# A convolution-attention and mixture-of-experts block on one core: eight slots per image regrouped into four stages, with parts of the layer norms moved

## What was changed

An iteration has four stages in place of eight slots. In a stage TensorE makes two hidden products, then the small products of that stage, then a whole pair's second product (four matmuls into both banks of `ps_y`, now one buffer of 1,024 columns), which VectorE weights in one instruction of 128x1024. Small products with the same shape of tile stand beside each other. The pipeline is one iteration deeper at the front and one at the end, and both output transposes use the bank `za`. In the layer norms the division of the sum by 64 moves from VectorE to GpSimd, the scale of the squares goes into ScalarE's Square, and epsilon is a 65th column of the squares that the sum takes along, so that VectorE's instructions for mean and variance go away. The diff, with the lines of the old order left out where new ones replace them:

```diff
@@ -32,14 +32,15 @@
 CHUNK = 512
 CHUNKS = TOKENS // CHUNK
 SLOTS = EXPERTS
-LAG = 4
+STAGES = SLOTS // 2
 LN1_EPS, LN2_EPS = 1e-6, 1e-5
+ROOT_CH = 8.0
 BIG = 3.0e38
 ROUTE_STEPS, SOFT_STEPS = 15, 2
 
 
 KEEP_START, KEEP_SHORT, KEEP_QK, KEEP_SOFTMAX = 16, 3, 7, 8
-ADDS = SLOTS - CHUNKS
+ADDS = CHUNKS * (EPAIRS - 1)
 X_LOADS = ((0, 1), (1, 2), (2, 4), (4, IMAGES))
 HALF_TILES = TILES // CHUNKS
 
...
@@ -67,20 +68,20 @@
     return slot // 2 + EPAIRS * (slot % 2)
 
 
-def second_product(slot, base, offset):
-
-    return Img(base, offset - (slot < LAG)), (slot - LAG) % SLOTS
+def second_product(stage, base, offset):
+
+    return Img(base, offset - (stage == 0)), (stage - 1) % STAGES
 
 
 def iterations(eng, body):
 
-    first, last = 2, IMAGES - 4
-    for it in range(-4, first):
+    first, last = 2, IMAGES - 6
+    for it in range(-5, first):
         body(0, it)
     with eng.Fori(first // 2, last // 2) as base:
         for step in range(2):
             body(base, step)
-    for it in range(last, IMAGES + 1):
+    for it in range(last, IMAGES + 2):
         body(0, it)
 
 
...
-        sq = [sb(f"sq{n}", [P, TILES, CH]) for n in (1, 2)]
+        sq = [sb(f"sq{n}", [P, TILES, CH + 1]) for n in (1, 2)]
...
-        gy = sb("gy", [P, 2, CHUNK])
+        gy = sb("gy", [P, 2, TOKENS])
...
-        ps_y = pb("ps_y", [P, 2, CHUNK])
+        ps_y = pb("ps_y", [P, TOKENS])
-        halves_bank = (zb, za)
...
-                c, y = Img(base, off), Img(base, off - 1)
+                b, y = Img(base, off + 1), Img(base, off - 2)
...
@@ -293,6 +295,8 @@
 
             def center(n, img):
                 pool.wait_ge(const_ready, CONSTANTS)
+                wait(pool, sums_ready[n], img.m + 1)
+                pool.tensor_tensor(mean[n][:, :], s_sum[n][:, :], one_over_ch[:, :], ALU.mult).then_inc(ln_mean[n], 1)
                 wait(pool, ln_mean[n], img.m + 1)
                 wait(pool, sq_ready[n], img.m)
                 wait(pool, xn_ready[n], img.m)
@@ -301,46 +305,51 @@
                                    ALU.subtract).then_inc(xc_ready[n], 1)
 
             def inverse_root(n, img):
-                wait(pool, ln_var[n], img.m + 1)
+                wait(pool, sqs_ready[n], img.m + 1)
                 wait(pool, xn_ready[n], img.m)
-                pool.tensor_tensor(rstd[n][:, :], var[n][:, :], minus_half[:, :], ALU.pow).then_inc(rstd_ready[n], 1)
+                pool.tensor_tensor(rstd[n][:, :], s_sq[n][:, :], minus_half[:, :], ALU.pow).then_inc(rstd_ready[n], 1)
 
             def body(base, off):
+                n, a, s, z = (Img(base, off + d) for d in (5, 4, 3, 2))
+                for stage in range(STAGES):
+                    if stage == 1 and a.exists():
+                        wait(pool, rstd_ready[0], a.m + 1)
+                        wait(pool, z_done, a.m - 1)
+                        pool.tensor_tensor(xn1[a.par][:, :, :], xc[0][:, :, :],
                                            rstd[0][:, :].unsqueeze(2).to_broadcast([P, TILES, CH]),
                                            ALU.mult).then_inc(xn_ready[0], 1)
+                    if stage == 2 and z.exists():
+                        center(1, z)
+                    if stage == 2 and n.exists():
+                        center(0, n)
+                    if stage == 2 and s.exists():
+                        wait(pool, soft_step, SOFT_STEPS * s.m + 2)
+                        wait(pool, pt_ready, s.m)
                         pool.tensor_tensor(probs[:, :, :], sc_exp[:, :, :],
                                            sc_inv[:, :].unsqueeze(2).to_broadcast([P, TILES, WIDTH]),
                                            ALU.mult).then_inc(probs_ready, 1)
+                    if stage == 2 and z.exists():
+                        inverse_root(1, z)
+
+
+                    c, pair = Img(base, off - (stage < 2)), (stage - 2) % STAGES
+                    if c.exists() and pair > 0:
+                        wait(pool, y_weighted, EPAIRS * c.m + pair + 1)
+                        for half in range(CHUNKS):
+                            at = slice(half * CHUNK, (half + 1) * CHUNK)
+                            wait(pool, gy_added, ADDS * c.m + CHUNKS * (pair - 1) + half - 1)
+                            pool.tensor_tensor(acc[c.par][:, at], acc[c.par][:, at], gy[:, pair % 2, at], ALU.add)\
+                                .then_inc(gy_added, 1)
+
+
+                    if stage == 0 and a.exists():
+                        inverse_root(0, a)
+                    if stage == 3 and n.exists():
+                        pool.wait_ge(const_ready, CONSTANTS)
+                        wait(pool, xc_ready[0], n.m + 1)
+                        pool.tensor_tensor(resid[:, n.m, :, :], resid[:, n.m, :, :],
+                                           bv_all[:, :].unsqueeze(1).to_broadcast([P, TILES, CH]),
+                                           ALU.add).then_inc(x_biased, 1)
             iterations(pool, body)
 
         @block.scalar
...
@@ -352,29 +361,49 @@
             def square(n, img):
                 wait(act, xc_ready[n], img.m + 1)
                 wait(act, sqs_ready[n], img.m)
-                nc.scalar.activation(sq[n][:, :, :], xc[n][:, :, :], ACT.Square).then_inc(sq_ready[n], 1)
+                nc.scalar.activation(sq[n][:, :, 0:CH], xc[n][:, :, :], ACT.Square, scale=1.0 / ROOT_CH).then_inc(sq_ready[n], 1)
 
             def body(base, off):
+                n, a, s, z, b, c = (Img(base, off + d) for d in (5, 4, 3, 2, 1, 0))
+
+                def hidden(slot):
+                    e = expert_of(slot)
+                    if c.fixed and c.m == 0 and slot == 0:
+                        act.wait_ge(b1_loaded, 16)
+                    wait(act, mm1_done, SLOTS * c.m + slot + 1)
+                    nc.scalar.activation(h[:, slot, :], ps_h[:, slot % 2, :], ACT.Gelu, bias=b1_col[:, e:e + 1])\
+                      .then_inc(h_ready, 1)
+
+                for stage in range(STAGES):
+                    if c.exists():
+                        hidden(2 * stage)
+                    if stage == 2 and z.exists():
+                        square(1, z)
+                    if stage == 3 and n.exists():
+                        square(0, n)
+                    if c.exists():
+                        hidden(2 * stage + 1)
+                    if stage == 0 and b.exists():
+                        wait(act, mm1_done, SLOTS * (b.m - 1))
+                        wait(act, x2_done, b.m + 1)
+                        nc.scalar.copy(x2t[b.par][:, :], zb[:, :]).then_inc(x2t_ready, 1)
+                    if stage == 0 and z.exists():
+                        wait(act, z_done, z.m + 1)
+                        wait(act, o_done, z.m)
+                        nc.scalar.copy(z_t[:, :, :], za[:, :]).then_inc(z_ready, 1)
+                    if stage == 1 and s.exists():
+                        wait(act, soft_shifted, s.m + 1)
+                        wait(act, probs_ready, s.m)
+                        nc.scalar.activation(sc_exp[:, :, :], sc_sh[:, :, :], ACT.Exp).then_inc(soft_exp, 1)
+                    if stage == 1 and b.exists():
+                        wait(act, route_step, ROUTE_STEPS * b.m + 3)
+                        wait(act, cw_ready, b.m)
+                        nc.scalar.activation(lg_exp[:, :, :], lg[:, :, :], ACT.Exp).then_inc(gate_exp, 1)
+                    if stage == 2 and a.exists():
                         wait(act, t_done, a.m + 1)
                         wait(act, qk_done, a.m)
                         nc.scalar.copy(xt[:, :, :], zb[:, :]).then_inc(xt_ready, 1)
+                    if stage == 3 and a.exists():
                         wait(act, qk_done, a.m + 1)
                         wait(act, s_done, a.m)
                         if a.fixed and a.m == 0:
...
@@ -413,24 +428,13 @@
 
 
             def norm_sum(n, img):
+                wait(dve, ln_mean[n], img.m)
                 nc.vector.reduce_sum(s_sum[n][:, :], resid[:, img.m, :, :], AX.X).then_inc(sums_ready[n], 1)
 
-            def norm_mean(n, img):
-                wait(dve, sums_ready[n], img.m + 1)
-                wait(dve, xc_ready[n], img.m)
-                nc.vector.tensor_scalar(mean[n][:, :], s_sum[n][:, :], 1.0 / CH, None, ALU.mult)\
-                  .then_inc(ln_mean[n], 1)
-
             def norm_squares(n, img):
+                wait(dve, rstd_ready[n], img.m)
                 wait(dve, sq_ready[n], img.m + 1)
                 nc.vector.reduce_sum(s_sq[n][:, :], sq[n][:, :, :], AX.X).then_inc(sqs_ready[n], 1)
-
-            def norm_var(n, img, eps):
-                wait(dve, sqs_ready[n], img.m + 1)
-                wait(dve, rstd_ready[n], img.m)
-                nc.vector.tensor_scalar(var[n][:, :], s_sq[n][:, :], 1.0 / CH, eps, ALU.mult, ALU.add)\
-                  .then_inc(ln_var[n], 1)
-
 
             def score_max(img):
                 wait(dve, s_done, img.m + 1)
...
```

(205 more changed lines are left out.)

274 lines of the change are left out of this document (22 added, 252 removed).

## The computation

```python
# x: (16, 32, 32, 64) f32
def _L0_conv_ref(inputs, Wq, bq, Wk, bk, Wv, bv):
    q = jnp.einsum('bhwc,cd->bhwd', inputs, Wq) + bq      # 64 -> 8
    k = jnp.einsum('bhwc,cd->bhwd', inputs, Wk) + bk      # 64 -> 8
    v = jnp.einsum('bhwc,cd->bhwd', inputs, Wv) + bv      # 64 -> 64
    scores = jnp.einsum('bhwd,bhvd->bhwv', q, k)          # within a row of 32
    attn = jax.nn.softmax(scores, axis=-1)
    return jnp.einsum('bhwv,bhvc->bhwc', attn, v)

def _L0_ffn_ref(x, gate_w, gate_b, W1, b1, W2, b2):       # 8 experts, hidden 128
    logits = xf @ gate_w + gate_b
    probs = jax.nn.softmax(logits, axis=-1)
    top2_vals, top2_idx = jax.lax.top_k(probs, 2)
    cw = jnp.zeros((N, Ee)).at[jnp.arange(N)[:, None], top2_idx].add(top2_vals)
    def step(acc, params):
        w1, bb1, w2, bb2, we = params
        h = jax.nn.gelu(xf @ w1 + bb1, approximate=False)
        y = h @ w2 + bb2
        return (acc + we[:, None] * y, None)
    out, _ = jax.lax.scan(step, jnp.zeros_like(xf), (W1, b1, W2, b2, cw.T))
    return out

x = x + _L0_conv_ref(_ln_c(x), ...)     # layer norm over 64 channels, eps 1e-6
t = x.reshape(16, 1024, 64)
t = t + _L0_ffn_ref(_ln_t(t), ...)      # layer norm over 64 channels, eps 1e-5
```

## Where the time went without the edit

| what | value |
| --- | --- |
| median of 3 runs | 425.03 us (424.93 to 426.43) |
| the profiled execution | 425.07 us, its span 423.0 us |
| mean granted TensorE clock | 0.992 of full speed |
| DVE (VectorE) busy | 319.3 us, 75% of the span |
| ACT (ScalarE) busy | 265.9 us, 63% |
| POOL (GpSimd) busy | 256.4 us, 61% |
| PE's share of the chain that ended last | 78% |
| gelu on ACT, 128x1024 | 128 times, 1115 ns each |
| weighting on DVE, 128x512 | 128 times, 745 ns (`gy`), 747 ns (`acc`) |
| addition on POOL, 128x512 | 96 times, 1276 ns |
| power on POOL, 128x8 | 32 times, 1644 ns |
| mean on DVE, 128x8 | 32 times, 658 ns |

### Its profile

One profiled execution on the slowest core, in us unless ns is written; L12 is line 12 of the kernel. 1 busy time (PEld: TensorE's weight loads), 2 busy tenths in 40 slices (PEclk: granted clock), 3 DMA queues, 4 the chain that ended last, 5 costly groups with the idle time before them and its releaser, 6 DMA issues.

```text
span 423.0 us, 9361 instructions
## 1 busy us (share of the span) xinstructions
PE 400.7 (95%) x2992; PEld 171.8 (41%) x2992; DVE 319.3 (75%) x768; ACT 265.9 (63%) x320; POOL 256.4 (61%) x231
## 2 busy tenths in 40 slices
PE   5778899999999999999999999999999999999994
PEld 5657453434334343434334343434334442423221
DVE  2266859798888889798888889798888768575544
ACT  1344568677666848687666848677666847574740
POOL 7655554856657583856657583856657544552535
PEclk9999999999999999999999999999999999999998
DMA  5990080718054351817063351817063452718362
GB/s 121 178 183 2 7 198 12 191 29 186 16 139 91 99 128 31 196 26 189 11 148 78 92 134 30 196 26 184 15 152 74 101 128 58 170 43 183 85 143 50
DMA packets 43942, 43.64 MB, mean 103 GB/s; under 512 B 31632, under 2 KB 35728, under 8 KB 43920
## 3 DMA queue, kind: packets, MB, share of 16 engines
q1 hardware_dynamic: 42736, 43.06, 44.9%
q10 hardware_dynamic: 1184, 0.30, 0.3%
HBM read 38.62 MB, written 4.72 MB: 102 GB/s over the span
## 4 chain that ended last, share of the span: by engine, by line
PE 78%; DVE 8%; issue 7%; POOL 4%; ACT 1%; DMA 1%; POOLq 0%; DVEq 0%
PE ps_h L649 28%; PE ps_y L649 25%; PE za L649 11%; PE zb L649 6%; PE za L664 2%; PE zb L690 2%; PE zb L664 2%; DVE probs_t L564 2%; PE zb L679 1%; POOL rstd L306 1%; DMA resid<-in_x 1%; POOL acc L342 1%; DVE cw L529 1%; POOL xn L326 1%; POOL xc L299 1%
## 5 line engine op out<-in xcount | busy, mean ns | idle before, releaser
L371 ACT ACTIVATE h<-ps_h,b_col 128x1024 f32<-128x1024 f32 x128 | 142.2, 1115 | 83.7 <-PE ps_h L649 83.2
L342 POOL TENSOR_TENSOR acc<-acc,gy 128x512 f32<-128x512 f32 x96 | 122.2, 1276 | 114.5 <-DVE gy L639 114.1
L649 PE MATMUL ps_h<-x2t,w_sb 64*128 64x512 f32 x512 | 144.9, 644 | 0.0
L649 PE MATMUL ps_y<-h,w_sb 128*64 128x512 f32 x512 | 137.0, 614 | 0.4 <-DVE gy L639 0.3
L639 DVE SCALAR_TENSOR_TENSOR gy<-ps_y,b_col,cw_all 128x512 f32<-128x512 f32 x96 | 71.5, 745 | 23.8 <-PE ps_y L649 20.1
L649 PEld LDWEIGHTS ps_h<-x2t,w_sb 64*128 64x128 f32 x512 | 38.9, 185 | 64.8 <-issue 50.5
L306 POOL TENSOR_TENSOR rstd<-var,minus_half 128x8 f32<-128x8 f32 x32 | 52.6, 1644 | 9.0 <-DVE var L431 8.6
L649 PEld LDWEIGHTS ps_y<-h,w_sb 128*64 128x64 f32 x512 | 26.2, 135 | 59.3 <-DVE acc L639 22.0
L299 POOL TENSOR_TENSOR xc<-resid,mean 128x512 f32<-128x512 f32 x32 | 33.4, 1045 | 19.9 <-DVE mean L421 16.2
L639 DVE SCALAR_TENSOR_TENSOR acc<-ps_y,b_col,cw_all 128x512 f32<-128x512 f32 x32 | 23.9, 747 | 22.3 <-PE ps_y L649 22.0
L355 ACT ACTIVATE sq<-xc 128x512 f32<-128x512 f32 x32 | 20.1, 628 | 20.7 <-POOL xc L299 20.6
(11 more groups left out here) (71 smaller groups left out, 467.2 us busy)
## 6 DMA issues: line engine op xcount, KB each, us to landing
cw_all<-cw_rows SPq DMA_DIRECT2D x128, 256.0 KB, 5.3
out<-resid SPq DMA_DIRECT2D x15, 256.0 KB, 2.6
cw_rows<-cw_t SPq DMA_DIRECT2D x64, 8.0 KB, 1.4
w_sb<-in_L_ffn_W SPq DMA_DIRECT2D x3, 256.0 KB, 5.0
resid<-in_x SPq DMA_DIRECT2D x1, 512.0 KB, 4.4
resid<-in_x SPq DMA_DIRECT2D x1, 256.0 KB, 4.2
resid<-in_x ACTq DMA_DIRECT2D x1, 256.0 KB, 4.6
out<-resid SPq DMA_DIRECT2D x2, 128.0 KB, 2.0
```

The lines of the kernel that those rows point to most:

```text
L342: pool.tensor_tensor(acc[c.par][:, at], acc[c.par][:, at], gy[:, event % 2, :], ALU.add)\
L371: nc.scalar.activation(h[:, slot, :], ps_h[:, slot % 2, :], ACT.Gelu, bias=b1_col[:, e:e + 1])\
L649: return nc.tensor.matmul(*args, start=True, stop=True)
```

## A guess before measuring

The prediction took TensorE to bound the loop at 23.88 us an image, with closer-following blocks saving 1.9 us. It summed 425 - 27 (loop) + 1 (new small waits) = 399 us, filling and emptying about even, range 390 to 412.

## Measured

Change in run time: -3.5%.

The changed kernel takes 409.36 us (median of 4 runs, 409.09 to 414.11), against 425.36 us of the kernel before in 4 runs: a ratio of 0.9646, 95% interval 0.9574 to 0.9719. It is about 16 us faster.

A forecast was written before the change was run, and what follows sets the result against it.

The forecast's parts named there:

- The price of a block: TensorE's loop: a second hidden product of the same shape adds only 0.86 us; pairs save 0.20 us, second-product pairs 0.15.
- VectorE's lighter load: VectorE in the loop: some 2 us less of its 20.0 us an image, counting for nothing by itself.
- The wait before the attention's product: TensorE behind the output additions: named above all among new small waits, for which 1 us was allowed together.
- The step that failed: the filling: Filling and emptying of the pipeline: the deeper pipeline costs about as much as the fuller iterations give back.
- 27 us for 14.5 images: TensorE's loop: 1.9 us less an image, so about 22.0 us; 27 us over 14.5 images at the loop's pace.
- The way to the slower side: Second product's one buffer: pairs wait for VectorE's weighting, 0.6 us in 64 stages, 38 us, giving 437 us; slower 0.05.

## Looking back

### Why the prediction was right in its direction and too large in its sum

**The main cause.** The kernel became faster because TensorE changes the shape of its tiles less often. Counted in blocks of equal shape, an image had 24 of them (eight hidden products, eight halves of a second product, one of which the attention's product joins, and eight small blocks) and now has 13 (four, four and five). A small matmul of another shape between paired products, against one of equal shape in the same 128 places, made the changed kernel 42.0 us slower (467.7 against 425.7 us), 0.164 us for each of the 256 added changes (one execution of each; between hidden products, where both small matmuls load 128 columns of weights, the timelines give 0.16 us as well). Eleven changes fewer at that price are 1.8 us an image. TensorE's timelines agree: without its wait an image takes 23.7 us before (23.88 less 0.21) and 21.9 us after (22.23 less 0.37), 1.8 us less. The Trainium skill says, in its page "TensorEngine Tiling (Array Packing)", section "Tiling Modes", Key Properties, that a change of the tiling mode, as against a change of tile within one, drains the TensorE; the pair of kernels with separators agrees, with 0.164 us for a change.

**The price of a block was right.** The prediction took from two rows that a second hidden product of the same shape costs 0.86 us and not 1.06, and guessed 0.15 us for a second product. After the change two hidden products take 1.92 us (1.06 + 0.86) and a pair's second product 1.87 us (1.01 + 0.86): 0.20 and 0.15 us saved.

**VectorE's lighter load is by itself not the cause.** The prediction said that other engines' savings count for nothing by themselves. With the layer norms' edits alone the kernel before had 26.7 us less work on VectorE and took 430.7 us, 1.1% more and not less. TensorE's waits for the probabilities and the shifted scores had grown, the one for the probabilities from 0.21 us to 0.52 us.

**The wait before the attention's product was under-sized.** The prediction named this wait and allowed 1 us for all new small waits over the whole kernel. It stands in eleven images with 0.36 to 0.92 us, 6.3 us over the span: TensorE waits for two output additions that stand on VectorE behind the weighting of the last stage. With these two additions put before that weighting the kernel took 404.65 us, 4.7 us less than the changed one (5.7 us between the profiled spans, 407.0 and 401.3 us), and an image took 21.9 and 22.1 us by turns. In the kernel before only every second image had its wait of 0.21 us, so its images took 23.73 and 23.88 us by turns and the prediction read the longer one.

**The step that failed: the filling.** The prediction said that the deeper pipeline's cost and its fuller iterations cancel. The first hidden product starts at 51.50 us and not at 45.33, and nothing at the end gives it back (29.1 against 28.9 us). What sets the pace there is the second norm of the next image, a chain from the attention's output product through VectorE, GpSimd and ScalarE to a transpose on TensorE. That transpose starts at about the same time in both kernels (54.12 us after, where TensorE waited 0.62 us for it, and 55.06 before), but it stands 2.6 us behind the start of the first hidden product in the new order and 9.7 us behind it in the old one. By these rows an earlier first hidden product would only have been followed by a longer wait. TensorE's own order there counts for little: after the change a wait of 2.4 us for a copy of the transposed input and seven matmuls that only fill idle time stand ahead of the first hidden product, and with the copy earlier and those seven matmuls left out the kernel took 416.8 us, no less than 409.4. The chain took 9.3 and 10.5 us in both, TensorE waited 3.8 and 4.6 us in one piece for it, and behind these waits the granted clock was about 0.5. How far another order of the chain itself would shorten the filling was not tried.

**The loop, 22.4 us where 26 were forecast.** The forecast had 27 us for 14.5 images, less 1 us for new waits. With the two output additions moved, the stretch from the first hidden product of image 0 to that of image 15 was 27.8 us shorter than in the kernel before. So the 27 us were about right, and the shortfall of the changed kernel's loop is the wait in front of the attention's product: moving the additions gives back 5.4 us in this stretch, where 1 us was allowed. The whole difference is then 27.8 us gained, 5.4 lost on the wait, 6.2 in the filling and 0.2 at the end: 16.0 us.

**The way to the slower side.** The single buffer of the second product, with its weighting of 1,024 columns behind VectorE's routing work, was to cost 0.6 us a stage in the worst case. It cost nothing in the loop of the changed kernel: the only wait of the second product in the whole span is one of 1.48 us in the emptying. With the output additions moved it shows a little, some 0.3 us in every second image. There is another way to slower that the prediction did not have. With TensorE's order regrouped and all other engines left as they were, the blocks were cheaper (389.1 us busy against 400.7) and the kernel took 452.6 us, 6.1% more than before, on waits for the probabilities of up to 1.8 us in the middle of the loop. So the gain needs both, the grouping and operands that are ready where a group stands. Which of the change's other edits (VectorE's order, the deeper pipeline, the joined weighting) matter most for that was not separated.

### What to carry to other kernels

Where TensorE is busy all the time, count the changes of tile shape in its timeline and price one from two rows, a block alone and a doubled block; here it was worth 0.16 us, and eleven fewer an image made the kernel 3.5% faster. Group equal shapes only together with the order of the engines that feed them, and look afterwards for a short wait that comes back in every iteration: moving two instructions of VectorE was worth about another 5 us. A deeper pipeline's filling is a term of its own, read from the start of the first main product.

### What the hardware showed that was not expected

An instruction of VectorE can be long because of GpSimd. In the loop after the change (VectorE's timeline, then GpSimd's):

```profile
203.76 1.16 DVE L533 TENSOR_TENSOR cw<-chosen_exp,lg_inv 128x64 f32<-128x64 f32 x1
...
206.78 1.03 DVE L571 TENSOR_TENSOR xn<-xc,rstd 128x512 f32<-128x512 f32 x1
```

```profile
203.53 2.51 POOL L341 TENSOR_TENSOR acc<-acc,gy 128x512 f32<-128x512 f32 x2 [0.56 <-DVE gy L646]
205.98 1.28 POOL L350 TENSOR_TENSOR resid<-resid,bv_all 128x512 f32 x1
```

The same two instructions took 0.46 and 0.69 us before, where GpSimd was idle or near the end of an instruction. Here each starts while GpSimd runs an instruction with two inputs and ends shortly after that one does (the first of the two additions at half of 2.51 us, so at about 204.8, the bias addition at 207.26). The Trainium skill says, in its page "SBUF — State Buffer", section "SBUF: two separate sides", that VectorE and GpSimd share a pair of ports, which one of them holds for a whole instruction when VectorE's has two inputs from SBUF and GpSimd's reads SBUF too; these rows agree, with 0.7 and 0.34 us of waiting that are counted as busy. This delay stands in front of the last weighting, and so in the chain that makes the attention's product wait.

Idle time of TensorE can be paid once more afterwards. With the filling reordered, TensorE was idle for 3.80 and for 4.57 us; the granted clock was 0.50 from 38 to 46 us and 0.53 from 58 to 67 us, behind these waits. In the changed kernel, whose waits in that part are at most 2.4 us, it is 1.00 in the same two stretches. With TensorE's order alone changed, it was 0.66 for 5 us behind a wait of 1.79 us. The length of the wait alone does not tell it. The kernel with the two output additions moved has the same wait of 2.40 us, which ends at about 33 us, as the changed kernel, and the clock fell behind it there and not in the changed kernel; the kernel before had it fall behind a wait of 2.00 us. The two stretches, the moved additions first, then the kernel before:

```profile
33.20:36.20 3.00, 3.00 (x12) 2.31 (x11) 2.74 (x5) 1.94 (x4) 2.98 (x3) 0.50 0.00 0
```

```profile
51.50:54.50 3.00, 3.00 (x9) 1.50 (x10) 0.31 (x2) 2.93 (x5) 2.31 (x2) 0.50 0.54 150
```
